# Gate products placed ahead of the head splits, and the decays' stacks packed to 32 rows a head

**Profile.** The page is one execution under the profiler, slowest core; times in us unless marked ns, Lnnn a source line. Parts: engine busy times, 40 slices in busy tenths (PEclk is TensorE's granted clock), DMA queues, the critical chain, the costliest instruction groups (busy, mean ns, idle before and its releaser), DMA issues.

```text
span 455.8 us, 11821 instructions
## 1 busy us (share of the span) xinstructions
PE 416.0 (91%) x4370; PEld 265.2 (58%) x4370; DVE 374.7 (82%) x1060; ACT 323.1 (71%) x675; POOL 223.8 (49%) x322
## 2 busy tenths in 40 slices
PE   7879998899999979928999999999989999999995
PEld 4545544556666644616656777776655666767442
DVE  6547999867989987978978998999998789898643
ACT  3459869665655348865999999877467579999360
POOL 7316789945666769013365521255675655212000
PEclk9769999899999999977999999999999999999898
DMA  4981000480000000000000000000000000000001
GB/s 118 277 113 26 1 2 1 133 220 2 2 0 1 2 0 3 0 0 2 1 1 3 4 2 3 3 2 2 1 0 2 2 2 1 4 2 3 1 0 47
DMA packets 26004, 11.31 MB, mean 25 GB/s; under 512 B 16358, under 2 KB 22876, under 8 KB 25948
## 3 DMA queue, kind: packets, MB, share of 16 engines
q1 hardware_dynamic: 25948, 10.56, 9.5%
HBM read 10.03 MB, written 0.52 MB: 23 GB/s over the span
## 4 chain that ended last, share of the span: by engine, by line
PE 50%; DVE 30%; ACT 9%; issue 6%; POOL 3%; DMA 1%; DVEq 0%; ACTq 0%
PE psum L741 16%; PE psum L929 6%; PE psum L914 3%; PE psum L915 3%; PE psum L916 3%; DVE qs L1760 3%; DVE stats L1366 3%; POOL work L681 3%; DVE z L1374 2%; PE psum L1024 2%; PE psum L1010 2%; DVE at L1661 2%; PE psum L1114 2%; DVE work L1649 2%; PE psum L1066 2%
## 5 line engine op out<-in xcount | busy, mean ns | idle before, releaser
L600 POOL TENSOR_TENSOR rstd<-mv,mhalf 128x1 f32<-128x1 f32 x88 | 48.9, 559 | 109.3 <-DVE mv L1368 108.9
L681 POOL TENSOR_TENSOR work<-work 128x512 f16<-128x512 f32 x64 | 74.6, 1189 | 34.6 <-ACT work L1204 34.6
L741 PE MATMUL psum<-identb 128*128 128x512 bf16 x251 | 74.6, 399 | 5.3 <-ACT identb L1147 3.3
L1760 DVE TENSOR_REDUCE qs<-psum 128x4 f16<-128x512 f32 x96 | 59.6, 688 | 3.6 <-PE psum L1024 3.2
L1141 ACT ACTIVATE phase<-psum 128x1024 f16<-128x1024 f16 (+2 forms) x60 | 51.2, 875 | 8.2 <-PE psum L741 5.4
L1254 ACT ACTIVATE work<-psum 128x512 f32<-128x512 f32 x64 | 37.2, 594 | 27.6 <-PE psum L916 26.2
L929 PE MATMUL psum<-wout,work 128*128 128x128 f16 x768 | 49.1, 222 | 4.1 <-POOL work L681 2.6
L1204 ACT ACTIVATE work<-work 128x512 f16<-128x512 f32 x64 | 38.7, 627 | 18.7 <-DVE work L1649 12.2
L929 PEld LDWEIGHTS psum<-wout,work 128*128 128x128 f16 x768 | 45.8, 99 | 9.9 <-POOL work L681 4.8
L1325 ACT ACTIVATE phase<-psum 128x512 f32<-128x512 f32 x96 | 50.3, 638 | 0.6 <-PE psum L741 0.2
L914 PE MATMUL psum<-zTh,split 128*128 128x512 f16 x128 | 48.7, 381 | 0.3 <-POOL zTl L686 0.3
(11 more groups left out here) (340 smaller groups left out, 934.6 us busy)
## 6 DMA issues: line engine op xcount, KB each, us to landing
stage_f<-in_L_ffn_W_in SPq DMA_DIRECT2D x1, 2048.0 KB, 10.6
stage_f<-in_L_ffn_w SPq DMA_DIRECT2D x1, 2048.0 KB, 8.5
x<-in_x SPq DMA_DIRECT2D x1, 512.0 KB, 4.4
c<-in_ctx SPq DMA_DIRECT2D x1, 512.0 KB, 5.6
w<-in_L_ffn_W SPq DMA_DIRECT2D x2, 256.0 KB
out<-x SPq DMA_DIRECT2D x8, 64.0 KB, 1.6
phase<-in_L_ffn_w_up SPq DMA_DIRECT2D x1, 192.0 KB
phase<-in_L_ffn_w_gate SPq DMA_DIRECT2D x1, 192.0 KB
```

What stands on the lines that cost most here:

```text
L600: ch.do(pool.tensor_tensor(rstd[:, col:col + 1], mv[:, col, 1:2], mhalf[:, 0:1], ALU.pow), sem("rstd_ready"))
L681: ch.do(pool.tensor_tensor(hidl[:, n % 2, k, :], act[:, n % 2, k, :], hidh[:, n % 2, k, :], ALU.subtract), sem("hid_low"))
L741: return mm_(out, a, b_, start=True, stop=True)
L1760: ch.do(v.tensor_reduce(groups(qs[:, b, :, 3 * DA:3 * DA + 1], 4)[:, j], u, AX.X, ALU.max, negate=True), free_of(stage, b, f"s{j}"))
```

**Starting point.**

| | before |
|---|---|
| median of 3 runs | 456.38 us |
| the profiled execution | 457.53 us, span 455.8 us |
| granted TensorE clock, mean | 0.959 |
| TensorE (PE) busy | 416.0 us, 91% |
| VectorE (DVE) busy | 374.7 us, 82% |
| ScalarE (ACT) busy | 323.1 us, 71% |
| GpSimd (POOL) busy | 223.8 us, 49% |
| chain that ended last | PE 50%, DVE 30%, ACT 9%, issue 6%, POOL 3% |

**Computes.**

```python
gate_in = jnp.concatenate([q, k, v], axis=-1)          # q = layernorm(x), k = v = ctx
itilde = jnp.einsum('bsd,hd->bhs', gate_in, Wi_w) + Wi_b[None, :, None]
ftilde = jnp.einsum('bsd,hd->bhs', gate_in, Wf_w) + Wf_b[None, :, None]
csum = jnp.cumsum(jax.nn.log_sigmoid(ftilde), axis=-1)
Fmat = csum[..., :, None] - csum[..., None, :]
F_act = jnp.where(mask, Fmat, -jnp.inf)                # mask: lower triangle
Dtilde = F_act + itilde[..., None, :]
max_d = jnp.max(Dtilde, axis=-1, keepdims=True)
D = jnp.exp(Dtilde - max_d)
Ctilde = jnp.einsum('bhid,bhjd->bhij', qh, kh) * D / TAU
maxit = jnp.maximum(jnp.abs(jnp.sum(Ctilde, axis=-1, keepdims=True)), jnp.exp(-max_d))
Htilde = jnp.einsum('bhij,bhjd->bhid', Ctilde, vh) / (maxit + 1e-06)
```

**Change tried.** The last items of `x0_z`, `x0_t` and `x0_gate` are placed ahead of the first items of `x0_split`. The fill of `mst` goes from VectorE to GpSimd (behind the last `x0_norm`), and the fills of `qs` and `ks` go to `x0_forget`, behind the instruction that ScalarE's softplus waits for. The addition of two gate weights on GpSimd goes from behind the fifth `x0_norm` to behind the last. `ast` and `mst` give a head 32 columns instead of 64, so a transpose takes four heads instead of two and `am` has 4 slots instead of 8. In `x0_score` the decay products go in the order 0, 2, 1, 3, and TensorE waits for its own products 0 and 2 before it issues 1 and 3, which use other row groups. `WARM` is raised by 6 fillers ahead of `x0_forget` and by 3 ahead of the first `x0_stack`.

```diff
-    "x0_norm": [1, 2, 3, 5, 7, 9, 11, 13], "x0_z": [4, 6, 8, 10, 12, 19, 24, 25],
-    "x0_t": [14, 15, 20, 21, 26, 28, 29, 32], "x0_gate": [16, 17, 22, 23, 27, 31, 33, 34],
-    "x0_split": [18, 30, 38, 45, 47, 53, 59, 66], "x0_forget": [35], ...
+    "x0_norm": [1, 2, 3, 5, 7, 9, 11, 13], "x0_z": [4, 6, 8, 10, 12, 14, 15, 16],
+    "x0_t": [17, 18, 21, 22, 25, 26, 29, 30], "x0_gate": [19, 20, 23, 24, 27, 28, 31, 32],
+    "x0_split": [33, 34, 38, 45, 47, 53, 59, 66], "x0_forget": [35], ...
 WARM = {
-    ... ("x0_forget", 0): 8,
-    ("x0_stack", 0): 3, ...
+    ... ("x0_forget", 0): 14,
+    ("x0_stack", 0): 6, ...
         mst, am, q0, k0, qk0, avT0, sq = carve(
-            phase, ((NB * H0, SLOT0), F16), ((2, 8, P), F16), ...
+            phase, ((NB * H0, SLOTA), F16), ((2, 4, P), F16), ...
-        v0, ast = carve(work, ((NB, H0 * n0 + SLOTA - n0), F32), ((NB * H0, SLOT0), F16))
+        v0, ast = carve(work, ((NB, H0 * n0 + SLOTA - n0), F32), ((NB * H0, SLOTA), F16))
 # GpSimd
-                if stage == "x0_norm" and b == HALF:
+                if stage == "x0_norm" and b == NB - 1:
                     banks.emptied(pool, "setup", 0, "gate_w")
                     ch.do(pool.tensor_tensor(wifT[:, 1, :], wifT[:, 1, :], wifT[:, 2, :], ALU.add), sem("w_kv_ready"))
+                    ch.do(pool.memset(mst.rearrange("p h s -> p (h s)").bitcast(F32), 0.0), sem("mst_zeros"))
 # TensorE, x0_stack
                     for i, st in enumerate((ast, mst)):
-                        for j in range(4):
-                            h = b * H0 + 2 * j
-                            o = (4 * i + j) * P
-                            last = tr(u[:, o:o + P], st[:, h:h + 2, :].rearrange("p h s -> p (h s)"), ident16[:, :])
+                        for j in range(2):
+                            h = b * H0 + 4 * j
+                            o = (2 * i + j) * P
+                            last = tr(u[:, o:o + P], st[:, h:h + 4, :].rearrange("p h s -> p (h s)"), ident16[:, :])
 # TensorE, x0_score
-                    for j in range(4):
+                    for j in (0, 2, 1, 3):
+                        if j == 1:
+                            pe.wait_ge(sem("am_half"), 2 * (b + 1))
                         for g in range(2):
-                            r = 64 * g
-                            last = mm_(us[g][:, j * P:(j + 1) * P], am[r:r + 6, b % 2, j, :], am[r:r + 6, b % 2, 4 + j, :],
+                            r = 64 * (j % 2) + 32 * g
+                            last = mm_(us[g][:, j * P:(j + 1) * P], am[r:r + 6, b % 2, j // 2, :], am[r:r + 6, b % 2, 2 + j // 2, :],
                                        start=False, stop=(j == 3))
+                            if j == 2:
+                                last.then_inc(sem("am_half"), 1)
 # ScalarE, x0_stack
-                    copy_free(stage, b, "am", am[:, b % 2, :, :], lambda u: as16(u).rearrange("p (s q) -> p s q", s=8))
+                    copy_free(stage, b, "am", am[:, b % 2, :, :], lambda u: as16(u)[:, 0:4 * P].rearrange("p (s q) -> p s q", s=4))
 # VectorE, x0_split, b == 0
-                        ch.do(v.memset(mst.rearrange("p h s -> p (h s)").bitcast(F32), 0.0))
                         ch.do(v.memset(q0[:, :, :, 3 * D0:SLOT0], 0.0))
                         ch.do(v.memset(k0[:, :, :, 3 * D0:SLOT0], 0.0), sem("stack_zeros"))
                         ch.sync()
                         ch.do(v.memset(ast[:, :, 3:6], 1.0))
+                        dve.wait_ge(sem("mst_zeros"), 1)
                         ch.do(v.memset(mst[:, :, 0:3], 1.0))
-                        ch.do(v.memset(qs[:, :, :, 3 * DA:4 * DA], 0.0))
-                        ch.do(v.memset(ks[:, :, :, 3 * DA + 1:4 * DA], 0.0))
-                        ch.do(v.memset(ks[:, :, :, 3 * DA:3 * DA + 1], 1.0), sem("stacks_filled"))
 # VectorE, x0_forget
                     ch.do(stt(ga[:, :, :], gf[:, :, :], -1.0, gf[:, :, :], ALU.mult, ALU.max), sem("abs_f"))
+                    ch.do(v.memset(qs[:, :, :, 3 * DA:4 * DA], 0.0))
+                    ch.do(v.memset(ks[:, :, :, 3 * DA + 1:4 * DA], 0.0))
+                    ch.do(v.memset(ks[:, :, :, 3 * DA:3 * DA + 1], 1.0), sem("stacks_filled"))
                     dve.wait_ge(sem("softplus"), 1)
 # VectorE, x0_gate, last batch
+                        loaded(dve, "c")
                         ch.do(v.tensor_reduce(cm[:, :], c[:, :, :].rearrange("p b (h d) -> p (b h) d", d=D0), AX.X, ALU.add))
```

More of the change, by code:

```diff
@@ L446, in gated_stack @@
         mst, am, q0, k0, qk0, avT0, sq = carve(
-            phase, ((NB * H0, SLOT0), F16), ((2, 8, P), F16), ((2, H0, SLOT0), F16),
+            phase, ((NB * H0, SLOTA), F16), ((2, 4, P), F16), ((2, H0, SLOT0), F16),
             ((2, H0, SLOT0), F16), ((2, 8, P), F16), ((2, 2, P), F32), ((2, D), F32))
```

**Effect.** The edit saved 1.1% of the run time.

The changed kernel takes 452.11 us (median of 4 runs, 448.78 to 453.5) against 456.59 us of the kernel before: ratio 0.9893, 95% interval 0.9865 to 0.992, faster by about 4.5 us. Run again beside the kernel before, the same kernel took 454.14 us (452.27 to 455.28, 6 runs) against 456.58: ratio 0.9937, interval 0.9912 to 0.9962, faster by 2.4 us between the medians. A ratio isn't the quotient of the two medians and can differ from it by up to 0.2%. The profiled execution of after took 452.09 us, its span is 450.3 us, 5.5 us under that of before, and the mean granted TensorE clock went from 0.959 to 0.979.

What follows compares the result with a forecast made beforehand. Up to 27 us one chain across engines was taken to bind, with VectorE's fills in it; later VectorE binds. -4 - 1.5 + 1 = -4.5 us gave 451.9, called 451.5 us for a shorter low-clock stretch; range 447.5 to 455 us.

Steps and rivals of the forecast that it cites:

- the sum of the prediction: Whole kernel: -4 us at the front, -1.5 us after the decays, +1 us given back, making -4.5 us, 451.9 us.
- The fills leave the chain: Front, before the last three normalisations: VectorE's fills move away, last gate product ends at 15 us, not 18.9; about 4 us.
- The qs and ks fills hide under the softplus: Forget gates: fills of 0.48 and 0.81 us move under ScalarE's softplus, which VectorE waits for anyway.
- With the hole closed the clock stays high: TensorE, idle gap at 12 to 16 us filled: clock stays high, fourteen fillers cost about 3 us, 6 at low clock.
- The halved transposes and copies save 1.5 us at the start: After the decays, TensorE full at 0.50: halving decay transposes and 1.03 us evictions saves about 1.5 us over the first batches.
- The wait between halves 0.15 us in each of eight batches: Decay products: waiting for the finished first half costs about 0.15 us in each of eight batches, part of it hidden.
- three more fillers 0.7 us: TensorE: three added fillers cost 0.7 us, counted with the wait for the first half as 1.5 us, part hidden.
- A shorter low-clock stretch may add a little: TensorE's clock: less time at the low clock may gain a little beyond 451.9 us; called 451.5 us.
- giving back: Wait for the first half plus three more fillers: 1.5 us lost again, part hidden, entered as +1 us.
- The strongest way to slower: Clock falls anyway, fillers overrun (+2.5 us), split wait costs 0.6 us a batch (+4): about 459 us; slower had chance 0.06.
- The second half: Decay products: the split wait costs 0.6 us a batch (+4 us), cancelling the front's 4 us.

**Why the prediction of 451.5 us came true, with terms that were off.**

**The main cause.** The first attention starts its batches earlier. In the profiled executions the first power on GpSimd (one power a batch, near its end) starts at 34.0 us instead of 40.1, and the end comes 5.5 us sooner. The 6.1 us come in three parts. The decays (the stacks of a and m) are ready at 24.0 us instead of 27.0: 3.0 us. From there to the first power a kernel with 64 columns a head needs 11.3 to 11.4 us at the full clock and one with 32 columns 9.9 to 10.0, in two and four traces: the halved transposes and copies are worth 1.4 us. And the kernel before needed 13.1 us there, 1.8 more than its form needs at the full clock: the low-clock stretch it had was worth the rest, 1.7 us.

**In the medians the parts don't add up.** With the packing and its wait alone the kernel took 451.64 us against 456.78 (ratio 0.9897), as much as the whole change, though its decays were ready only 1.4 us earlier in the trace. With everything but the packing it took 454.98 us (0.9955), and with order and moved fills alone 454.62 us against 456.58 (0.9964). So that the new order adds anything to the packing is not shown by the times: the medians of the whole change, 452.11 and 454.14 us, are not below that of the packing alone. That the sum of the prediction, 451.9 us, fell so close to the first of these is in part luck: terms that were too large and terms that were too small made up for each other. Against the second set of runs, 454.14 us, it is 2.2 us too low.

**The clock decides how much of the work saved is seen.** The whole change was profiled twice: once the clock stayed full through the front and the decays were ready at 24.0 us, once it fell under the gate products, ahead of the fourteen fillers, and they were ready at 26.6 us; medians 452.11 and 454.14 us. The packing alone, with the mean clocks of its runs at 0.974 to 0.978, gained 1.0%. With 0.85 us of zero fill put back ahead of its gates its runs had 0.952 to 0.974, and it took 455.61 us against 456.43; with its transposes and copies doubled again 0.954 to 0.970, and 457.74 us. How much of these two losses is the work and how much the clock that came with it isn't separated: in both profiled executions most of the stretch between decays and first power was at 0.50 (10.6 and 12.5 us of it), and it took 13.2 and 14.6 us. The Trainium skill, page "TensorE: Matmul & The Clock Gate", section "What's actually happening", says of the number of products that run at the low clock at the start of a kernel that "it's run-variable" for one and the same kernel. The two traces of one program here show such a difference in the midst of the front: the same fourteen fillers took 3.18 us in the one and 4.45 us in the other.

Point by point:

- *The fills leave the chain, about 4 us come off, the last gate product ends at 15 us.* Right in kind, too large. The sums of the gates start at 16.28 us, 18.94 before: 2.7 us, and 3.0 at the decays. With the fills gone the chain from 10.59 to 16.24 us is TensorE's own work, transposes, gate products and 0.87 us of fillers, but for two waits for ScalarE's copies of zT (0.28 and 0.29 us). And the first gate product starts at 10.59 us, behind the addition that the change moves back on GpSimd, instead of 10.31: with the addition put back it started at 10.33 us and the sums of the gates at 15.95, 0.3 us earlier.
- *The qs and ks fills hide under the softplus.* Right: from the sums of the gates to the next step of VectorE it is 2.56 us, 2.50 before.
- *With the hole closed the clock stays high, and the fillers cost about 3 us; at the low clock 6 us, overrunning by some 2 us.* This is the step that failed in part. In one trace of the whole change it is as said (3.43 us with the two products behind them). In the other the clock fell and the decays were 2.6 us late: 1.5 us of that are gate products at the low clock, which the prediction left out, and 1.1 us the fillers, which took 4.45 us. With GpSimd's addition put back the clock fell too, and the fillers took 4.87 us; with everything but the packing it didn't. So a closed hole kept the clock up ahead of the fourteen fillers in two traces of four. In the kernel before, with fourteen fillers there, three more ahead of the first stack and four in the hole, the fourteen ran at 0.50 but for the last, took 5.99 us and held VectorE 2.3 us longer, and the kernel was slower by 0.77%: the price of the bad case was right.
- *The halved transposes and copies save 1.5 us at the start, later VectorE binds.* Right in the traces: 1.4 us, and from first to last power 29.4 us against 29.3. In the times it was worth more: putting the doubled transposes and copies back into the kernel with the packing alone made it 1.3% slower, the clock included.
- *The wait between halves 0.15 us in each of eight batches, three more fillers 0.7 us, together 1.5 us, of which the sum takes 1.* The two make 1.9 us, not 1.5, and they are mis-sized and misplaced. The eight products of the decays took 0.40 us in the kernel before and 0.66 in that after, so the new grouping with its wait costs 0.26 us a batch; but the first four powers follow each other at 4.5 us in both kernels, and from first to last it is 29.2 to 29.3 us in four traces with 64 columns a head and 29.4 to 29.8 in six with 32, so little of it shows. It may be hidden only because the packing takes work away beside it: with the wait kept and the transposes and copies doubled again, first to last power took 30.5 us instead of 29.3. Nor do the fillers ahead of the forget gates show: in the whole change with eight of them the next step of VectorE came at 19.68 us, with fourteen at 19.69. The 1 us wasn't given back in these two traces.

The Trainium skill, page "TensorEngine Tiling (Array Packing)", section "Gotcha 1: PSUM Pressure", says why there is such a wait: row tiles can't write one PSUM bank at the same time, and the software has to keep them apart. No run here leaves it out; the trace gives only its price. TensorE's eight products of one batch at full clock, before, then after:

```profile
38.62 0.40 PE L849 MATMUL psum<-phase 6*128 6x128 f16 x8
```

```profile
32.61 0.66 PE L854 MATMUL psum<-phase 6*128 6x128 f16 x8
```

- *A shorter low-clock stretch may add a little.* Too small: 1.7 us. This and the missing 1 us of giving back made up for the gates, which fell short by 1 us.
- *The strongest way to slower: fillers overrun by 2.5 us and the wait costs 0.6 us a batch, 459 us.* The clock fell in one of the two traces of the whole change; the fillers overran by 1.1 us and the decays were 2.6 us late in all. The second half didn't come (0.26 us a batch, hidden; 0.6 over eight batches would be 4.8 us, not 4). The kernel stayed faster.

Last, 0.6 of the 6.1 us are gone at the end of the profiled execution, 0.1 between first and last power and 0.5 behind them, where nothing is changed. Over all eleven traces that last part took 383.6 to 388.1 us, and more where the clock was low for longer: 12 us at 0.50 in the shortest, 22 in the longest, 20 and 19 in the kernels before and after. So a difference of 2 us between two single runs can come from there alone. With the whole change and the old fillers the first power came 3.5 us later than with the new ones, and the span was only 0.2 us longer.

**What to carry to other kernels.**

Work taken off the start of a pipeline moves the stages behind it forward, even where they are bound by another engine: 6.1 us at the first batch were 5.5 at the end here. Taking work off TensorE and ScalarE in the steady part didn't shorten it (29.4 us against 29.3). Fillers that stand in order ahead of a product of the chain are a bet: at the full clock fourteen fit beside the softplus, at the low one they held the chain 1.1 to 2.3 us longer, and in the old order, with seven more elsewhere, they made the kernel slower by 0.77%. Compare the same stretch at the same granted clock in several traces before you price a part of such a change, and time the kernel more than once: one program gave 0.9893 and 0.9937.

**What the hardware showed that was not expected.**

- The clock fell behind a busy TensorE: with the addition back TensorE was busy 2.82 of 3.00 us from 12 to 15 us, and the clock over the next 3 us was 0.64. In the second trace of the whole change it was busy 4.40 of 5.00 us from 10 to 15 us, with a wait of 1.15 us that ended at 10.60; the clock was 0.84 over these 5 us and 0.50 from 15 to 20. With everything but the packing TensorE waited 1.06 us for the same addition, and the clock stayed at 1.00 through 70 us. What sets it apart is open.
- A low clock after the decays costs the packed form more than the other. With the old fillers 11.7 us at 0.50 made 13.5 us of 10.0, and with the old fill 10.6 us made 13.2; in the kernel before 9.3 us made 13.1 of 11.3. That is 0.3 us for each us at 0.50, against 0.2, in one trace each.
- The halved copy isn't half as long: 1,023 ns for 1,024 columns, 601 ns for 512.
- Behind the first attention, where the program is the same in all kernels, every trace has two to five stretches at 0.50, one of them near 200 us. They make 12 to 23 us together, and the time from last power to end grows with them, from 383.6 to 388.1 us.
